# Gate and up projections by seven half-depth products of fp16 blocks, with one of the four weight sums on GpSimd

## The diff under test

Two feature tiles make a pair (41 pairs of gate, 43 of up). The weights of a pair are four quarters (A11, A12, A21, A22: tile 1 or 2, first or second half of the depth), the activations four blocks (half of the depth, half of the tokens). The four output blocks of a pair (C11, C12, C21, C22) come from seven products of depth 16 x 128 instead of eight. The sums of activations are made once, at the start, into `X` with seven slabs; of the sums of weights S1, S2 and S4 are made by VectorE and S3 by GpSimd, in fp16. Each of two sets of three banks holds a pair; ScalarE copies a bank (a "snapshot") before further products go into it, and VectorE adds snapshot and bank. The first four gate tiles are made as before.

```diff
-CD = 4736
+CD = 3456
+NG = (IT - HP) // 2
+NP = NG + IT // 2
+NST = 2 * (NP - 2 - NG)
...
-    nc = bass.Bass("TRN2", target_bir_lowering=False)
+    nc = bass.Bass("TRN2", target_bir_lowering=False, dynamic_dma_scratch_size=8192)
...
+    prods = []
+    for p in range(NP - 1):
+        prods += [("P1", p), ("P5", p)] + ([("P4", p - 1)] if p else [])
+        prods += [("P6", p), ("P2", p), ("P3", p), ("P7", p)]
...
+    seq = []
+    for rnd in range(4):
+        teams = [0] * 4 + [1, 0] * (BITS - 4) + [1] * 4
...
# TensorE
+            def product(to, slot, slab, start):
+                for k in range(16):
+                    mm = h.matmul(banks[to][:], wslot[:, slot, k * 128:(k + 1) * 128], X[:, slab, k, :],
+                                  start=(start and k == 0), stop=(k == 15),
+                                  skip_group_check=not start)
+                mm.then_inc(p_prod, 1)
+            def p4(p):
+                h.wait_ge(v_add, add_at["C22", p])
+                product(3 * (p % 2), raw["A22", p], 6, False)
+            def p6(p):
+                h.wait_ge(v_sum, sum_at["S2", p])
+                h.wait_ge(a_snap, snap_at["s1", p])
+                product(3 * (p % 2), SB, 5, False)
+            def p3(p):
+                h.wait_ge(v_sum, sum_at["S4", p])
+                h.wait_ge(a_snap, snap_at["s5", p])
+                product(3 * (p % 2) + 1, SA, 3, False)
+            def p7(p):
+                h.wait_ge(g_sum, p + 1)
+                h.wait_ge(a_snap, snap_at["s16", p])
+                product(3 * (p % 2), raw["A21", p], 1, False)
# ScalarE
+            def take(i, p):
+                if p:
+                    c = ("C11", "C22", "C12")[i]
+                    if p - 1 < NG:
+                        h.wait_ge(a_silu, silu_at[c, p - 1])
+                    elif 2 * (p - 1 - NG) < NST:
+                        h.wait_ge(d_u[i], 16 * (p - NG))
+                    else:
+                        h.wait_ge(v_add, add_at[c, p - 1])
+                h.wait_ge(p_prod, prod_at[("P1", "P5", "P6")[i], p])
+                h.activation(snap[:, i, :], banks[3 * (p % 2) + (i == 1)][:], AF.Identity).then_inc(a_snap, 1)
+            for p in range(NG, NP):
...
+                take(0, p)
+                count(q, 0)
+                take(1, p)
...
+                    copy_c21(p - 1)
+                count(q, 1)
+                take(2, p)
+                count(q, 2)
# VectorE
+            def s4(p):
+                landed(("A12", p))
+                h.wait_ge(p_prod, prod_at["P5", p])
+                h.wait_ge(v_sum, sum_at["S2", p])
+                h.tensor_tensor(wslot[:, SA, :], wslot[:, raw["A12", p], :], wslot[:, SB, :],
+                                op=ALU.subtract).then_inc(v_sum, 1)
+            def add(c, p):
+                i, of, bank_no = {"C11": (0, "P2", 2), "C22": (1, "P7", 0), "C12": (2, "P3", 1)}[c]
+                h.wait_ge(p_prod, prod_at[of, p])
+                h.wait_ge(a_snap, snap_at[("s1", "s5", "s16")[i], p])
...
+                h.tensor_tensor(to, banks[3 * (p % 2) + bank_no][:], snap[:, i, :], op=ALU.add).then_inc(v_add, 1)
+            for p in range(NG, NP):
+                add("C22", p - 1)
+                s2(p)
...
+                    pending(q - 1, 2)
+                    count(q, 0)
...
+                s4(p)
...
+                count(q, 1)
+                pending(q, 0)
+                count(q, 2)
...
+                    add("C11", p)
+                    pending(q, 1)
...
+                    add("C12", p)
+                    s1(p + 1)
# GpSimd
+            def s3(p):
+                h.wait_ge(d_raw[raw["A11", p]], load_no["A11", p])
+                h.wait_ge(v_sum, sum_at["S1", p])
+                h.tensor_tensor(wslot[:, raw["A21", p], :], wslot[:, raw["A11", p], :], wslot[:, raw["A21", p], :],
+                                op=ALU.subtract).then_inc(g_sum, 1)
+            for a, p in loads:
+                if p and a == "A22":
+                    s3(p - 1)
...
```

More of the change, by code:

```diff
@@ L116, in build_program @@
     t_order = [x for x in units if x[0] in ("T", "TA")]
[L119 to L121 removed]
+    panels = ([("D", s, b, p) for s in range(3) for b in range(HB)
+               for p in range((SEGS[s][1] + PIECE - 1) // PIECE)]
               + [("W", b, p) for b in range(HB) for p in range(len(W2P))])
@@ L131, in w_landed, with tiles_of_pair, tok_landed, step_slot @@
         return 16 * (k // 4 + 1)
+    PAN = [0, 3, 2, 1]
+    prods = []
+    for p in range(NP - 1):
+        prods += [("P1", p), ("P5", p)] + ([("P4", p - 1)] if p else [])
+        prods += [("P6", p), ("P2", p), ("P3", p), ("P7", p)]
+    e = NP - 1
+    prods += [("P1", e), ("P5", e), ("P4", e - 1), ("P6", e), ("P3", e), ("P7", e), ("P2", e), ("P4", e)]
+    prod_at = {x: k + 1 for k, x in enumerate(prods)}
+    sums = [("S1", 0)]
+    for p in range(NP):
+        sums += [("S2", p), ("S4", p)] + ([("S1", p + 1)] if p < NP - 1 else [])
+    sum_at = {x: k + 1 for k, x in enumerate(sums)}
+    adds = [(c, p) for p in range(NP - 1) for c in ("C11", "C12", "C22")]
+    adds += [("C12", e), ("C22", e), ("C11", e)]
+    add_at = {x: k + 1 for k, x in enumerate(adds)}
+    snaps = [(c, p) for p in range(NP) for c in ("s1", "s5", "s16")]
+    snap_at = {x: k + 1 for k, x in enumerate(snaps)}
+    silus = [("std", it, h) for it in range(HP) for h in range(2)]
+    silus += [(c, p) for p in range(NG) for c in ("C11", "C12", "C22", "C21")]
+    silu_at = {x: k + 1 for k, x in enumerate(silus)}
+    PLACE = [2, 0, 1, 3, 4, 5, 6, 7, 8]
+    SB, SA = PLACE[6], PLACE[8]
+    raw = {("A11", 0): 0, ("A21", 0): 1, ("A22", 0): 2, ("A12", 0): 3,
+           ("A12", -1): 4, ("A21", -1): 5, ("A22", -1): 7}
+    for p in range(NP - 1):
+        raw["A11", p + 1] = raw["A12", p - 1]
+        raw["A21", p + 1] = raw["A21", p - 1]
+        raw["A22", p + 1] = raw["A11", p]
+        raw["A12", p + 1] = raw["A22", p - 1]
+    raw = {x: PLACE[v] for x, v in raw.items() if x[1] >= 0}
+    loads = [(a, p) for p in range(NP) for a in ("A11", "A21", "A22", "A12")]
+    load_no = {x: 16 * sum(raw[y] == raw[x] for y in loads[:k + 1]) for k, x in enumerate(loads)}
+    def tiles_of_pair(p):
+        return (HP + 2 * p, HP + 2 * p + 1) if p < NG else (2 * (p - NG), 2 * (p - NG) + 1)
+    seq = []
+    for rnd in range(4):
+        teams = [0] * 4 + [1, 0] * (BITS - 4) + [1] * 4
+        k = [0, 0]
+        for a in teams:
+            seq.append((2 * rnd + a, k[a]))
+            k[a] += 1
+    step_at = {x: k for k, x in enumerate(seq)}
+    def tok_landed(t):
+        return 16 * (2 + t // 2) if t % 2 == 0 else 16 * (1 + t // 2)
+    def step_slot(q, j):
+        k = 3 * q + j - 2
+        return k if 0 <= k < len(seq) else None
     def tiles_of(j):
@@ L175, in build_program @@
[L175 to L189, removed]
@@ new lines, in lay @@
+        def lay(at, *items):
+            with ExitStack() as st:
+                if at:
+                    sb(st, "pad_" + items[0][0], [128, at // 2], FP16)
+                return [sb(st, *x) for x in items]
+        X, = lay(0, ("X", [128, 7, 16, N], FP16))
+        kt_odd, = lay(114688, ("kt_odd", [128, 32, 256], FP16))
+        kst, kt_even = lay(136704, ("kst", [128, 2, N], FP16), ("kt_even", [128, 32, 256], FP16))
+        tok0, tok1 = lay(114688, ("tok0", [128, I], FP16), ("tok1", [128, I], FP16))
@@ new lines, in landed, with p1, p5 @@
+            def landed(x):
+                h.wait_ge(d_raw[raw[x]], load_no[x])
+            def p1(p):
+                landed(("A11", p))
+                if p < 2:
+                    h.wait_ge(a_silu, 3 * p + 1)
+                elif p - 2 < NG:
+                    h.wait_ge(a_silu, silu_at["C21", p - 2])
+                else:
+                    h.wait_ge(a_c21, p - 2 - NG + 1)
+                product(3 * (p % 2), raw["A11", p], 0, True)
+            def p5(p):
+                if p < 2:
+                    h.wait_ge(a_silu, 3 * p + 2)
+                else:
+                    h.wait_ge(v_add, add_at["C12", p - 2])
+                if p == 0:
+                    h.wait_ge(v_t, 16)
+                h.wait_ge(v_sum, sum_at["S1", p])
+                product(3 * (p % 2) + 1, SA, 4, True)
@@ L416, in block_mm @@
+            p = NP - 1
+            p1(p)
+            p5(p)
+            p4(p - 1)
+            p6(p)
+            p3(p)
+            p7(p)
+            p2(p)
+            p4(p)
             def block_mm(kind, final, b, pieces, key, moving, after):
@@ new lines, in scalar_program, with count @@
+            for p in range(NG):
+                if p:
+                    silu_of_add("C22", p - 1, 1, 1, 1)
+                take(0, p)
+                take(1, p)
+                if p:
+                    silu_c21(p - 1)
+                take(2, p)
+                silu_of_add("C11", p, 0, 0, 0)
+                silu_of_add("C12", p, 2, 0, 1)
+            def count(q, j):
+                n = step_slot(q, j)
```

(195 more changed lines are left out.)

652 lines of the change are left out of this document (324 added, 328 removed).

## The computation

```python
s = silu(einsum('bsh,ih->bsi', x, w_gate))
k = int(0.5 * I)
_, idx = top_k(-abs(s), k)          # for every token, the k smallest
s = s with s[idx] = 0.0
s = s * einsum('bsh,ih->bsi', x, w_up)
x = layernorm(x + einsum('bsi,hi->bsh', s, w_down))
x = layernorm(x + second_block(x))  # quarter-size weights, tiled four times
```

## Baseline

| what | before |
|---|---|
| time, median of 3 (lowest to highest) | 4659.21 us (4652.13 to 4936.44) |
| profiled execution, span | 4656.2 us (slowest of 8 cores; 4641.6 to 4656.2) |
| TensorE busy | 4526.8 us, 97% |
| VectorE busy | 1741.8 us, 37% |
| ScalarE busy | 1121.7 us, 24% |
| GpSimd busy | 213.0 us, 5% |
| granted TensorE clock, mean of core 4 | 0.991 |

### One profiled run, no edit

How to read it: one execution, slowest core, us unless ns; L and a number is a source line. 1 busy time by engine, 2 the same in 40 slices (tenths; PEclk the granted TensorE clock), 3 DMA queues, 4 the chain that set the end, 5 groups by cost and what they waited for, 6 DMA issues and landing times.

```text
span 4656.2 us, 55388 instructions; the slowest of 8 cores (4641.6 to 4656.2 us)
## 1 busy us (share of the span) xinstructions
PE 4526.8 (97%) x20846; PEld 2036.0 (44%) x21270; DVE 1741.8 (37%) x2689; ACT 1121.7 (24%) x1080; POOL 213.0 (5%) x396
## 2 busy tenths in 40 slices
PE   7999999999989999999999999999999999999997
PEld 2444444444434444444444444444444444444443
DVE  0111111111179979993122321212666523333113
ACT  1111111111188859880000000000110211111113
POOL 1000000000000000000000000000000000000000
PEclk9999999999989999999999999999999999999998
DMA  9767666667765585555558998878988444445547
GB/s 159 142 129 134 133 132 136 129 136 141 171 151 116 113 206 110 118 112 129 115 108 230 245 226 200 201 170 171 183 186 173 120 84 77 82 77 86 140 78 188
DMA packets 255543, 667.85 MB, mean 143 GB/s; under 512 B 27184, under 2 KB 72240, under 8 KB 222512
## 3 DMA queue, kind: packets, MB, share of 16 engines
q0 software_dynamic: 62448, 352.78, 46.0%
q1 hardware_dynamic: 164032, 238.61, 17.2%
q10 hardware_dynamic: 28800, 72.89, 4.3%
HBM read 865.43 MB, written 151.52 MB: 218 GB/s over the span
## 4 chain that ended last, share of the span: by engine, by line
PE 83%; DVE 9%; DMA 4%; issue 2%; ACT 0%; another core or an unknown queue 0%; DVEq 0%; SPq 0%; POOL 0%; ACTq 0%; POOLq 0%
PE bank L427 30%; PE bank L388 24%; PE bank L410 15%; PE bank L500 6%; DVE jd L722 6%; PE bank L504 6%; DMA xtb<-xT 1%; DMA tok<-ktok 1%; DMA sin<-sscr 1%; PE bank L373 1%; PE bank L486 1%; DMA wring<-w 1%; DVE qo L796 0%; DVE djunk L891 0%; DMA wring<-wd 0%
## 5 line engine op out<-in xcount | busy, mean ns | idle before, releaser
L410 PE MATMUL bank<-xtb,wring 128*128 128x512 bf16 x5394 | 1192.7, 381 | 28.9 <-DVE qo L796 22.8
L388 PE MATMUL bank<-xtb,wring 128*128 128x512 bf16 x5143 | 1127.3, 379 | 5.5
L410 PEld LDWEIGHTS bank<-xtb,wring 128*128 128x128 bf16 x5504 | 540.6, 98 | 681.2 <-issue 38.9
L388 PEld LDWEIGHTS bank<-xtb,wring 128*128 128x128 bf16 x5248 | 513.5, 98 | 619.2
L596 ACT ACTIVATE ja<-tok,thr 128x6272 int8<-128x6272 f16 x120 | 662.7, 5522 | 194.4 <-DMA tok<-ktok 90.9
L722 DVE TENSOR_SCALAR_CACHE_REDUCE jd<-tok,thr 128x4736 uint8<-128x4736 f16 x120 | 616.8, 5140 | 45.9 <-DMA tok<-ktok 45.7
L427 PE MATMUL bank<-wring,pc 128*128 128x512 bf16 x2006 | 442.3, 380 | 7.1 <-DMA wring<-wd 4.9
L705 DVE CAST sst<-gs 128x512 bf16<-128x512 f32 x172 | 74.7, 435 | 983.9 <-ACT gs L567 983.9
L427 PE MATMUL bank<-wring,pb 128*128 128x512 bf16 x2007 | 440.0, 379 | 2.2
L613 ACT ACTIVATE ajunk<-ro 128x512 bf16<-128x512 f32 x64 | 40.3, 630 | 1501.0 <-DVE ro L878 1500.2
L504 PE MATMUL bank<-xf,qring 128*128 128x512 bf16 x1334 | 320.8, 380 | 4.6 <-DVE hb L974 2.4
(11 more groups left out here) (124 smaller groups left out, 1857.2 us busy)
## 6 DMA issues: line engine op xcount, KB each, us to landing
wring<-wu POOLq DMA_DIRECT2D x86, 1024.0 KB, 9.0
wring<-wg POOLq DMA_DIRECT2D x82, 1024.0 KB, 10.4
wring<-wd POOLq DMA_DIRECT2D x80, 1024.0 KB, 11.4
qring<-w POOLq DMA_DIRECT2D x86, 576.0 KB, 5.4
rscr<-ro ACTq DMA_DIRECT2D x192, 256.0 KB, 8.4
rin<-rscr SPq DMA_DIRECT2D x128, 256.0 KB, 8.6
sscr<-sst SPq DMA_DIRECT2D x86, 256.0 KB, 9.9
kscr<-kst SPq DMA_DIRECT2D x86, 256.0 KB, 10.1
```

The lines of the kernel that those rows point to most:

```text
L388: mm = h.matmul(bank(u)[:], wring[:, w % 4, kc * 128:(kc + 1) * 128], xtb[:, kc, hf_ * N:(hf_ + 1) * N], start=(kc == 0), stop=(kc == KC - 1))
L410: mm = h.matmul(bank(u)[:], wring[:, w % 4, kc * 128:(kc + 1) * 128], xtb[:, kc, hf_ * N:(hf_ + 1) * N], start=(kc == 0), stop=(kc == KC - 1))
```

## A guess before measuring

TensorE was taken as the bound in the gate and up stages: 290 us of products saved gives 4369 us. Losses of 30, 15, 15 and 10 less 10 credited add 60: about 4430 us, range 4380 to 4520.

## Timing with the edit

Change in run time: -4.4%.

| what | before | after |
|---|---|---|
| time, median (lowest to highest) | 4657.93 us (4652.13 to 4936.44) | 4453.18 us (4450.16 to 4887.72) |
| ratio after to before | | 0.9561, 95% interval 0.9543 to 0.958 |
| profiled execution, span | 4656.2 us | 4451.8 us |
| TensorE busy | 4526.8 us | 4284.1 us |
| VectorE busy | 1741.8 us | 2363.7 us |

The kernel is 4.4% faster, about 205 us. The median of these cores over the four executions of the changed kernel is 4436.0 to 4441.5 us.

A forecast was written before the change was run, and what follows sets the result against it.

The forecast's parts named there:

- 1344 products fewer: Gate and up stages: seven products of 16 instead of eight over 84 pairs save 290 us, all on the path.
- this net at 60: Whole kernel: losses less the credited idle time add 60 us to 4369 us, giving about 4430 us.
- The narrow fit of ScalarE and VectorE: Up stage, per pair: ScalarE's 22.8 us and VectorE's 20.5 us of work both fit narrowly in TensorE's 24.2 us.
- the alternation of the two engines: Forty pairs: each loses about 0.4 us as the two engines alternate, 15 us.
- GpSimd's sum: Weight sum on GpSimd: no row gives a price; it has most of a pair's time.
- the way to a slower kernel: GpSimd and VectorE sums hinder each other, or buffers delay ScalarE: 30 us per up pair, about 4745 us; slower given 0.03.
- VectorE's price of 1.2 us for S2: VectorE, per pair: each of its three sums of 2048 fp16 columns takes 1.2 us.
- The changes of token tiles: Six token tile reloads share SyncE's queue with the stores that free snapshot buffers: some 5 us lost each, 30 in all.
- the first count's wait: Start of the up stage: the first count waits for the last keys to be stored and read back, some 15 us.
- The masks of the first down segment: End of the up stage: these masks bunch there and cost 10 us.
- The old kernel's own idle time: Ahead of the up products: TensorE's 29 us of idle time partly goes, crediting 10 us back.

## Looking back

### Why the prediction was right, and which of its terms were off

**The main cause.** The kernel is 205 us faster because it makes fewer products. The prediction said that the gate and up stages run at TensorE's rate and that 1344 products fewer are 290 us, all on the path. The products fell from 10752 to 9408 and the gate stage runs at the same 215.8 ns per product. With one product per pair made twice, so that there are 10752 again, the kernel takes 225 us more on cores 4 to 7 and is some 12 us slower than before the change; the other 65 of the 290 us were absorbed, half of them by TensorE's waits for ScalarE's copies (32.9 us on core 4), which the longer pairs take away. The gain is the count of products; the rest of the change, taken together, adds nothing to it.

**The total.** 4430 us were predicted, 4453 measured, inside 4380 to 4520. The 290 us became 205 because the losses of the new kernel in the two stages, read from missing weight loads, are 117 us against 34 in the old one. The prediction put this net at 60; it is 83.

**The narrow fit of ScalarE and VectorE.** Predicted were 22.8 and 20.5 us of work in 24.2 us (the parts given for VectorE add to 20.3). The counts took 6.59 and 3.81 us, as predicted. Between the changes of token tiles TensorE is busy all the time (232 loads per 50 us), so the term of 15 us for the alternation of the two engines in forty pairs was too much: there the loss is nil.

**GpSimd's sum.** The prediction gave GpSimd's sum of weights (S3) most of a pair's time, and named its rivalry with VectorE as the way to a slower kernel, with about 4745 us. The rivalry is real, and the slow kernel did not come. The step that missed is VectorE's price of 1.2 us for S2, the sum that runs beside S3: GpSimd's sum took 4.07 us, and S2 waited for it and took 5.03 in the mean, 3.8 us more per pair, which fills VectorE to 88% while counts run. In the gate stage and between tile changes that cost no time. With all four sums on VectorE, its sums fell from 7.3 to 4.9 us per pair and the kernel took 11 us less. Only 2 of these show in the stretch with the serial steps, where each count waits for VectorE's update: ScalarE's waits for thresholds shrank there, its waits for stores grew. Moving S3 behind S2 gained nothing, since another operation of VectorE then stood for 4.05 us. By the Trainium skill, page "SBUF — State Buffer", section "Who interferes with whom", VectorE and GpSimd share a pair of ports under an exclusive lock, so that an operation of VectorE with two SBUF inputs blocks fully while a GpSimd instruction reads SBUF. The trace agrees: S2, with two SBUF inputs, took 4.77 us beside a sum of 4.06.

**The changes of token tiles.** Predicted: 5 us at each of six loads, 30 in all, because stores stand behind the load in SyncE's queue. Measured: 36.5 us on average over cores 4 to 7, 40 on the slowest core, at the three places where the tiles change. The size was near, the reason largely wrong. With the loads on ScalarE's queue the time stayed the same and ScalarE still waited 8.23 us for a store at one change. With no later loads at all 13.8 of the 36.5 us came back. The other 22.7 remain. Around each change several counts in a row wait for the update of the one before, and by the predicted figures ScalarE has only 1.4 us to spare per pair; its waits for thresholds, 26 to 27 us in this stretch with the loads and without, make these serial steps the likely cause, but no run shows it. With all sums on VectorE these waits fell to 9 or 10 us, and those for stores rose (22 to 30 us with GpSimd's sum, 29 to 46 without it): taking one of the two away let the other come forward. Both at once were not tried.

**The start of the up stage.** 15 us were predicted for the first count's wait; weight loads worth 21.7 us are missing there. ScalarE and VectorE stood 20.6 and 22.5 us for the first token tile. The old kernel lost 23.5 us at the same turn.

**The masks of the first down segment.** This is the term that was mis-sized: 10 us predicted, 56 us lost at the end of the up stage, of which 43 come back when the masks and their loads are left out. The 22 masked tiles wait for all thresholds, for the stored silu, loaded into one of two buffers, and for about 2.6 us of VectorE each (0.43 + 3 x 0.69 and the gaps); they stand ahead of the last S4 (8.5 us of TensorE's wait) and of the first down products (18.0 us). The wait for that S4 is less the masks' work than the load: VectorE had stood 16.2 us for the first tile of silu, and one masked tile later made S4. The granted clock was 0.89 over these 200 us, against 0.98 without the masks. The prediction named the bunching but not its place ahead of the last sums, the wait for the stored silu or the clock. Of the other 11 to 13 us the cause was not isolated.

**The old kernel's own idle time.** 10 us of it were credited; at the beginning of its up stage and at its second set of token tiles it lost loads worth 34 us, and the same places of the new kernel are in its 117. The terms' errors offset in part: masks 46 us too little, tile changes 10 and start 7 too little (on the slowest core), alternation 15 too much, old idle time 24 too little credited, 24 us in all.

### What to carry to other kernels

Where a stage runs at TensorE's full rate, a product removed is worth its full price as long as the engines beside it fit the shorter period; count weight loads per stretch, since they show the losses and the clock in one number. Price the turns as well as the steady state: here the steady state lost nothing and the start, the tile changes and the end lost 117 us. Before a sum goes to GpSimd, look at what VectorE does meanwhile; here every operation of VectorE with two SBUF inputs that began while it ran stood until its end, however small, so work moved over to relieve VectorE may load it more. And when two waits follow each other at the same place, taking one away may show as the other.

### What the runs showed of the hardware

- A GpSimd sum of two 128 x 2048 fp16 tiles took 4.07 us, VectorE's of the same shape 1.22: 3.3 times. The Trainium skill, page "GPSIMD Engine Reference", section "Engine selection", puts GpSimd at about twice VectorE's time for operations with two inputs; for this shape and type the measurement decides.
- While that sum ran, VectorE's sum of two SBUF tiles waited for its end, and so did a 128 x 1 operation with two SBUF inputs (0.16 us alone, 4.05 us beside it). One input was enough where VectorE cleared the sign bits of a 128 x 512 tile: with S3 behind S2 this took 3.42 us beside the sum and 0.29 otherwise. Transposes of 128 x 512 (0.71 us) and a count (3.81 us) beside the sum kept their time. No addition of a bank and an SBUF tile began during a sum on core 4, from which these figures are, so whether those wait is not shown.
- fp16 products ran at the rate of the bf16 ones before: 4633 and 4634 weight loads in the same 1000 us, at a granted clock of 1.00.
- A store of 128 KB took about 2 us to land at the median; in the run with the token tiles on ScalarE's queue one held ScalarE for 8.23 us after a 2.75 MB load had been issued 4.8 us before it on that other queue: a separate queue did not shield it.
